# A mixture-of-experts feed-forward computed out of PSUM and handed over batch by batch, and int8 weights as three bf16 terms

**Profile.** The page is one execution under the profiler, slowest core; times in us unless marked ns, Lnnn a source line. Parts: engine busy times, 40 slices in busy tenths (PEclk is TensorE's granted clock), DMA queues, the critical chain, the costliest instruction groups (busy, mean ns, idle before and its releaser), DMA issues.

```text
span 695.6 us, 10762 instructions
## 1 busy us (share of the span) xinstructions
PE 554.5 (80%) x3879; PEld 442.0 (64%) x3879; DVE 461.8 (66%) x964; ACT 241.8 (35%) x430; POOL 318.9 (46%) x318
## 2 busy tenths in 40 slices
PE   3789899998987588776879999737669888489871
PEld 2666676787874466564668888625557777377651
DVE  4787775447353558787856888776665756557776
ACT  3355445222221445442112424312313333155530
POOL 6573311446639214545625875562623743611042
PEclk9999999999999689997759999855859999689996
DMA  9960000002200000000050441001000100000001
GB/s 169 307 158 24 24 2 1 24 1 69 69 1 24 22 1 1 1 1 24 0 129 24 107 129 46 9 15 46 1 0 2 45 1 1 0 1 1 2 18 45
DMA packets 9188, 26.87 MB, mean 39 GB/s; under 512 B 1968, under 2 KB 2736, under 8 KB 7856
## 3 DMA queue, kind: packets, MB, share of 16 engines
q1 hardware_dynamic: 9136, 26.19, 14.1%
HBM read 25.13 MB, written 1.05 MB: 38 GB/s over the span
## 4 chain that ended last, share of the span: by engine, by line
PE 47%; DVE 22%; POOL 13%; issue 13%; ACT 3%; DMA 0%; POOLq 0%; DVEq 0%; ACTq 0%
PE ps L583 12%; PE ps L614 7%; POOL arena L1412 4%; PE ps L394 3%; POOL wlo L1385 2%; PE ps L428 2%; PE ps L479 2%; PE ps L456 2%; POOL xn L1313 2%; DVE stats L1538 2%; PE ps L461 2%; PE ps L818 1%; POOL rstd L1297 1%; DVE x L2092 1%; PE ps L543 1%
## 5 line engine op out<-in xcount | busy, mean ns | idle before, releaser
L583 PE MATMUL ps<-arena,whi 128*128 128x512 f32 x464 | 168.0, 425 | 6.0 <-DVE tmpf L1820 4.0
L1412 POOL TENSOR_TENSOR arena<-tmpf,arena 128x512 fp32r<-128x512 f32 x58 | 76.8, 1326 | 154.7 <-ACT arena L971 154.7
L971 ACT ACTIVATE tmpf<-ps 128x512 f32<-128x512 f32 (+1 forms) x122 | 79.4, 651 | 150.5 <-PE ps L583 101.5
L583 PEld LDWEIGHTS ps<-arena,whi 128*128 128x128 f32 x464 | 94.8, 204 | 26.7 <-issue 4.4
L614 PE MATMUL ps<-whi,arena 128*128 128x256 f32 x464 | 95.4, 304 | 13.1 <-POOL arena L1412 13.1
L583 PE MATMUL ps<-arena,wlo 128*128 128x512 f32 x232 | 96.7, 417 | 0.0
L614 PEld LDWEIGHTS ps<-whi,arena 128*128 128x128 f32 x464 | 79.0, 201 | 19.6 <-POOL arena L1412 17.0
L614 PE MATMUL ps<-wlo,arena 128*128 128x256 f32 x232 | 67.9, 293 | 0.0
L1820 DVE SCALAR_TENSOR_TENSOR tmpf<-tmpf,ps 128x512 f32<-128x512 f32 x42 | 28.8, 686 | 49.5 <-ACT tmpf L971 36.9
L1297 POOL TENSOR_TENSOR rstd<-ve,half 128x2 f32<-128x2 f32 x32 | 23.4, 732 | 78.9 <-DVE ve L1547 72.6
L1385 POOL TENSOR_TENSOR wlo<-raww,whi 128x768 fp32r<-128x768 f32 x29 | 57.8, 1994 | 2.4
(11 more groups left out here) (251 smaller groups left out, 1197.2 us busy)
## 6 DMA issues: line engine op xcount, KB each, us to landing
raww<-in_wff SPq DMA_DIRECT2D x29, 384.0 KB, 3.0
rawk<-in_k SPq DMA_DIRECT2D x32, 128.0 KB, 7.2
rawk<-in_k SPq DMA_DIRECT2D x16, 256.0 KB, 4.8
x<-in_x SPq DMA_DIRECT2D x4, 256.0 KB, 8.4
ctx<-in_ctx SPq DMA_DIRECT2D x1, 1024.0 KB, 11.1
ctxT<-in_ctxT SPq DMA_DIRECT2D x1, 1024.0 KB, 10.1
out<-x SPq DMA_DIRECT2D x4, 256.0 KB, 2.3
cb<-in_cb SPq DMA_DIRECT2D x1, 640.0 KB, 12.1
```

The lines of the kernel that those rows point to most:

```text
L583: mm = pe.matmul(ps[:, bank, :], wt[:, w % WR, col + k * P:col + (k + 1) * P], xt[:, k, hh * HALF:(hh + 1) * HALF], start=n == 0, stop=n == 5)
L971: return nc.scalar.activation(out_, in_, func, **kw).then_inc(*tick)
L1412: nc.gpsimd.tensor_tensor(hlo[:, i % 3, :], tmpf[:, 2 + i % 2, :], hhi[:, i % 3, :].bitcast(F32), ALU.subtract).then_inc(*s.h_lo.tick(part ...
```

**Timings so far.**

| | before |
|---|---|
| median of three runs | 701.19 us (696.47 to 701.51) |
| the profiled execution | 697.52 us, span 695.6 us |
| TensorE matmul busy | 554.5 us (80%), 3,879 matmuls |
| VectorE busy | 461.8 us (66%) |
| ScalarE busy | 241.8 us (35%) |
| GpSimd busy | 318.9 us (46%) |
| mean granted TensorE clock | 0.890 |
| third feed-forward | about 465 to 600 us of the span |
| fourth attention | about 600 to 682 us of the span |

**Computes.**

```python
x = x + tanh(g_xattn[0]) * xattn0(layernorm(x), ctx)
x = x + tanh(g_ffn[0])   * ffn0(layernorm(x), ...)
x = x + tanh(g_xattn[1]) * xattn1(layernorm(x), ctx, ...)
x = x + tanh(g_ffn[1])   * ffn1(layernorm(x), ...)
x = x + tanh(g_xattn[2]) * xattn2(layernorm(x), ctx)
x = x + tanh(g_ffn[2])   * ffn2(layernorm(x), gate_w, w1, w2, w3, ws1, ws2, ws3)
x = x + tanh(g_xattn[3]) * xattn3(layernorm(x), ctx)
x = x + tanh(g_ffn[3])   * ffn3(layernorm(x), weight, bias)

def ffn2(x, gate_w, w1, w2, w3, ws1, ws2, ws3):      # 8 experts of hidden size 128, top 2, one shared
    xf = x.reshape(-1, 256)
    top_scores, sel_idx = top_k(sigmoid(xf @ gate_w.T), 2)
    routed = 0
    for k in range(2):
        xs = xf * top_scores[:, k][:, None]           # the score scales the token ahead of both products
        h = silu(einsum('td,ehd->teh', xs, w1)) * einsum('td,ehd->teh', xs, w3)
        routed += einsum('teh,te,edh->td', h, one_hot(sel_idx[:, k], 8), w2)
    return silu(xf @ ws1.T) * (xf @ ws3.T) @ ws2.T + routed

def xattn3(q, k, v):                                  # 8 heads, cut along the token axis
    qh, kh, vh = q.reshape(32, 32, 256), k.reshape(32, 32, 256), v.reshape(32, 32, 256)
    sm = softmax(einsum('bdm,bdn->bmn', qh, kh) / sqrt(32), axis=-1)
    return einsum('bmn,bcn->bcm', sm, vh)             # back to (4, 256, 256)

def ffn3(x, weight, bias):
    w_scale = clip(max(abs(weight), axis=1), 1e-8, None) / 127
    w_q = clip(round(weight / w_scale[:, None]), -128, 127)
    x_scale = maximum(max(abs(x), axis=2) / 127, 1e-12)
    x_q = clip(round(x / x_scale[..., None]), -128, 127)
    return einsum('bnd,od->bno', x_q, w_q) * x_scale[..., None] * w_scale + bias
```

**Patch.** In the third feed-forward ScalarE now takes two readings of the broadcast score from PSUM, a plain copy (`gate_w`) and its square. VectorE multiplies the gate by the copy into a buffer of its own (`gate_in`, in the space of `ctx`), of which ScalarE takes the tanh; the hidden product is formed from the gate and up results as they stand in PSUM and is multiplied by half the square at the end. The last batches' results, statistics, normalisation and splitting are issued one batch at a time, those of batch 0 among the last items. The int8 weights are multiplied by their scale and the gate of the last feed-forward, and the products are split into three bf16 terms; the last matmuls run over the three terms, and one vector operation for each 128 tokens multiplies by the token's scale and adds to x. The quantisation of the third batch of tokens and the last additions change their place in VectorE's order.

```diff
@@ -295,6 +292,10 @@
+def earlier_scaled(i, step=1):
+return next((j for j in range(i - step, -1, -step) if scaled_block(2, items[2][j][0]) is not None), None)
...
@@ -798,15 +799,16 @@
     pe.wait_ge(*s.wmx.at("w3"))
-    for o in range(2):
-        pe.matmul(ps[:, 4, o * P:(o + 1) * P], cf[:, C_ONE:C_ONE + P], wd3[:, o, :], start=o == 0, stop=True,
-                  skip_group_check=True)
-    for k in range(KC):
-        for o in range(2):
-            mm = pe.transpose(ps[:, 5, :].bitcast(BF16)[:, k * S + o * P:k * S + (o + 1) * P],
-                              w3q[:, o, k * P:(k + 1) * P], identb)
-    mm.then_inc(*s.pe_wT.tick("w3"))
-    bank_read[4] = bank_read[5] = s.wT.at("w3")
+    for n in range(3):
+        for k in range(KC):
+            for o in range(2):
+                at = n % 2 * 512 + k * S + o * P
+                mm = pe.transpose(ps[:, 4 + n // 2, :].bitcast(BF16)[:, at:at + P],
+                                  w3q[n][:, o, k * P:(k + 1) * P], identb)
+        if n:
+            mm.then_inc(*s.pe_wT.tick("w3", n))
+    bank_read[4] = s.wT.at("w3", 1)
+    bank_read[5] = s.wT.at("w3", 2)
...
@@ -916,16 +918,17 @@
             queries(b + 1, 3, 6)
-        if b == B - 1 and h in (0, 4):
+        if b == B - 1 and h in (2, 6):
             tokens3(h // 4)
-        if b == B - 1 and h in (2, 6):
-            products3(h // 4)
+        if b == B - 1 and h == 4:
+            products3(0)
     values(B - 1, 1)
+    products3(1)
+    spread_sums(B - 1, 1)
+def feed_forward3():
     tokens3(2)
-    spread_sums(B - 1, 1)
-def feed_forward3():
     products3(2)
...
@@ -947,10 +950,11 @@
         for k in range(KC):
-            mm = pe.matmul(ps[:, out_bank, 0:C], xqT[:, b % 2, k, t * P:(t + 1) * P], w3T[:, k, :],
-                           start=k == 0, stop=k == 1)
+            for n in range(3):
+                mm = pe.matmul(ps[:, out_bank, 0:C], xqT[:, b % 2, k, t * P:(t + 1) * P], w3T[:, n, k, :],
+                               start=k == 0 and n == 0, stop=k == 1 and n == 2)
         mm.then_inc(*s.pe_b.tick(7, b, t))
-        bank_read[out_bank] = s.v_step.at("y", b, t)
+        bank_read[out_bank] = s.x_done.at(7, b) if t else s.v_step.at("y", b)
...
@@ -1081,14 +1085,18 @@
             act.wait_ge(*s.pe_bc.at(part, i))
-            if i >= 2 and scaled(i - 2):
-                act.wait_ge(*s.u_done.at(part, i - 2))
-            act_op(tmpf[:, 4 + i % 2, :], ps[:, bank_of["bc", part, i], :], copy, s.bc_sb.tick(part, i))
+            if earlier_scaled(i) is not None:
+                act.wait_ge(*s.wg_done.at(part, earlier_scaled(i)))
+            act_op(gate_w, ps[:, bank_of["bc", part, i], :], copy, s.c_sb.tick(part, i))
+            if earlier_scaled(i, 2) is not None:
+                act.wait_ge(*s.h_done.at(part, earlier_scaled(i, 2)))
+            act_op(tmpf[:, 4 + i % 2, :], ps[:, bank_of["bc", part, i], :], ACT.Square,
+                   s.bc_sb.tick(part, i))
...
         if part == 2 and scaled(i):
-            act.wait_ge(*s.a1_done.at(part, i))
-            src = tmpf[:, 2 + i % 2, :]
+            act.wait_ge(*s.wg_done.at(part, i))
+            src = gate_in
         else:
...
@@ -1142,6 +1150,8 @@
             keys(3, K3_ITEMS.index(i), "k31")
+    if part == 2:
+        split_high3(0)
     high(n - 1)
...
@@ -1236,11 +1246,11 @@
-    split_high(0)
-    act.wait_ge(*s.pe_wT.at("w3"))
-    act_op(ws3, ps[:, 4, 0:C], copy, s.a_step.tick("ws3"), scale=tg[:, 7:8])
-    act_op(w3T.rearrange("p k o -> p (k o)"), ps[:, 5, 0:C].bitcast(BF16), copy, s.wT.tick("w3"))
-    split_high(1)
+    for n in (1, 2):
+        act.wait_ge(*s.pe_wT.at("w3", n))
+        act_op(w3T[:, 2 * n - 2:n + 1, :, :].rearrange("p n k o -> p (n k o)"),
+               ps[:, 3 + n, 0:(3 - n) * C].bitcast(BF16), copy, s.wT.tick("w3", n))
+    split_high3(1)
     for g in range(H3 // 2):
...
@@ -1394,6 +1404,12 @@
+def split_low3(b):
+    pool.wait_ge(*s.x_hi.at(b))
+    nc.gpsimd.tensor_tensor(split3(b)[1], xn[:, b, :, :], split3(b)[0].bitcast(F32),
+                            ALU.subtract).then_inc(*s.x_lo.tick(b))
 def feed_forward(part):
...
@@ -1406,6 +1422,8 @@
             normalise(4, 1)
+        if part == 2 and i == n - 2:
+            normalise(6, 0)
         pool.wait_ge(*s.h_hi.at(part, i))
...
@@ -1425,7 +1443,11 @@
     following = 2 * part + 2
-    if part != 1:
+    if part == 2:
+        split_low3(0)
+        normalise(6, 1)
+        split_low3(1)
+    if part == 0:
         normalise(following, 0)
...
@@ -1498,16 +1520,14 @@
 feed_forward(2)
-for b in range(B):
-    pool.wait_ge(*s.x_hi.at(b))
-    nc.gpsimd.tensor_tensor(split3(b)[1], xn[:, b, :, :], split3(b)[0].bitcast(F32),
-                            ALU.subtract).then_inc(*s.x_lo.tick(b))
+for b in range(2, B):
+    split_low3(b)
 pool.wait_ge(*s_b3.last())
...
     if b < B - 1:
-        pool.wait_ge(*s.q_done.at(7, b))
+        pool.wait_ge(*s.xn_done.at(7, b))
         nc.gpsimd.tensor_tensor(x[:, b * TB:(b + 1) * TB, :], x[:, b * TB:(b + 1) * TB, :],
...
@@ -1772,13 +1792,24 @@
         link(V.reciprocal(w_inv, wsc))
+        link(V.tensor_scalar(wsc, wsc, tg[:, 7:8], None, AL.mult))
     elif step == 1:
...
                                  AL.mult, AL.add))
-            link(V.tensor_scalar(wd3[:, o, :], ident, wsc[:, o:o + 1], None, AL.mult))
+        link(V.tensor_scalar(w3y, w3y, 1.5 * 2.0 ** 23, 127.0, AL.subtract, AL.min))
+    elif step == 2:
+        for o in range(2):
+            link(V.tensor_scalar(w3y[:, o * C:(o + 1) * C], w3y[:, o * C:(o + 1) * C], -128.0, wsc[:, o:o + 1],
+                                 AL.max, AL.mult))
     else:
-        to_int8(w3q.rearrange("p o c -> p (o c)"), w3y).then_inc(*s.wmx.tick("w3"))
+        rest = w3y.rearrange("p (o c) -> p o c", o=2)
+        for n in range(3):
+            ins = V.tensor_copy(w3q[n], rest)
+            if n < 2:
+                link(ins)
+                link(V.tensor_tensor(rest, rest, w3q[n], AL.subtract))
+        ins.then_inc(*s.wmx.tick("w3"))
...
@@ -1796,24 +1827,29 @@
         if part == 2 and i < n and scaled(i):
-            dve.wait_ge(*s.bc_sb.at(part, i))
+            dve.wait_ge(*s.c_sb.at(part, i))
             dve.wait_ge(*s.pe_g.at(part, i))
-            if i >= 2:
-                dve.wait_ge(*s.h_lo.at(part, i - 2))
-            V.tensor_tensor(tmpf[:, 2 + i % 2, :], ps[:, bank_of["g", part, i], :], tmpf[:, 4 + i % 2, :],
-                            AL.mult).then_inc(*s.a1_done.tick(part, i))
+            if earlier_scaled(i) is not None:
+                dve.wait_ge(*s.th_done.at(part, earlier_scaled(i)))
+            V.tensor_tensor(gate_in, ps[:, bank_of["g", part, i], :], gate_w,
+                            AL.mult).then_inc(*s.wg_done.tick(part, i))
...
         if part == 2 and scaled(i):
-            link(V.scalar_tensor_tensor(a, th, 1.0, a, AL.add, AL.mult))
+            V.scalar_tensor_tensor(th, th, 1.0, ps[:, bank_of["g", part, i], :], AL.add, AL.mult).then_inc(
+                *s.a1_done.tick(part, i))
+            wait_last(s.a1_done)
             dve.wait_ge(*s.pe_u.at(part, i))
-            V.tensor_tensor(th, ps[:, bank_of["u", part, i], :], c, AL.mult).then_inc(
+            V.tensor_tensor(th, ps[:, bank_of["u", part, i], :], th, AL.mult).then_inc(
                 *s.u_done.tick(part, i))
             wait_last(s.u_done)
-            V.scalar_tensor_tensor(a, a, 0.5, th, AL.mult, AL.mult).then_inc(*s.h_done.tick(part, i))
+            dve.wait_ge(*s.bc_sb.at(part, i))
+            if i >= 2:
+                dve.wait_ge(*s.h_lo.at(part, i - 2))
+            V.scalar_tensor_tensor(a, th, 0.5, c, AL.mult, AL.mult).then_inc(*s.h_done.tick(part, i))
             return
...
@@ -1841,6 +1877,8 @@
             add2(3)
+        if part == 2 and i == SECOND[part]:
+            hidden(i - 1)
...
@@ -1869,16 +1907,14 @@
-            ahead = i < n and scaled(i) and scaled(i - 1)
-            if ahead:
-                weighted_gate(i)
-            if i:
+            if i and i != SECOND[part]:
                 hidden(i - 1)
...
                 add(0)
+                statistics(6, 0)
+            weighted_gate(i)
+            if i == n - 1:
                 add(1)
-            if not ahead:
-                weighted_gate(i)
...
@@ -1894,9 +1930,13 @@
             keys(3, K3_ITEMS.index(i), "k32")
-        if part == 2 and i in (6, 8, 10):
+        if part == 2 and i in (6, 8, 10, 12):
             quantise_weights((i - 6) // 2)
-    for half in range(2):
+    if part == 2:
+        statistics(6, 1)
+        add(2)
+        add(3)
+    for half in range(2 * (part < 2)):
         if half:
...
@@ -2128,9 +2168,12 @@
         row_maxima3(*divmod(i, H3))
+        if i == 3:
+            statistics(6, 2)
         if i == H3 - 1:
...
     max_rows(6, 0)
+    statistics(6, 3)
     for i in range(B * H3):
...
@@ -2152,16 +2195,11 @@
         if b == B - 1:
-            if h == 1:
+            if h == 3:
                 quantise_tokens(1)
```

(88 more changed lines are left out.)

**Predicted.** The prediction took TensorE to carry most of the time where the change acts, though not always fed. It summed 701.2 - 7 - 4 - 9.5 - 2.5 + 4 = 682 us, range 674 to 692.

**Effect.** Faster: a run takes 3.3% less time than it did.

The changed kernel takes 676.96 us (median of four runs, 675.99 to 677.41) beside 700.68 us for the kernel before on the same chip: ratio 0.9673, 95% interval 0.9645 to 0.9701. On another chip the same pair gave 0.9729 (0.9660 to 0.9798). The spans of the two profiles are 695.6 and 675.6 us.

A forecast was written before the change was run, and what follows sets the result against it.

The forecast's parts named there:

- its first step: Third feed-forward: the weighted gate's own buffer ends its wait for GpSimd, returning 7 of TensorE's 10.9 us of idling.
- the last reciprocal: End of the kernel: moving the third quantisation behind VectorE's reciprocal, which began only at 679.22, gains 2.5 us.
- the handover: Boundary before the attention: batch 0 normalised and split during the last items gains 7.5 us, plus 2 for the clock.
- The start of the stage: Early third feed-forward: the fourth item's hidden product ahead of the token transposes gains 4 us of TensorE's waits.
- the clock: Boundary: TensorE's first 16 matmuls took 4.02 us, about twice their later pace; 2 us counted as gain.
- The costs: Statistics between row maxima, twelve transposes for four, three times the last products: about 4 us lost, partly paid by fusion.
- The rival forecast: Third feed-forward: Square reloads ScalarE's table twice per item, adding some 20 us, about 712 us; slower by over 1%: 0.03.

**Why the prediction was right in its time, and where its steps missed.**

The forecast, 682 us within 674 to 692, holds the 677 us measured, and the direction came true. That its sum came out near is in part luck: its first step named the wrong part of the change, a gain of 2.5 us for the last reciprocal did not arise, the handover brought 3.8 us of 9.5, and the places of the last feed-forward's steps, which brought some of the gain, stood nowhere in it. Lengths below called "the stages" run from the transposes of the first token weights of the third feed-forward to the end of the kernel: 214.6 us before, 194.3 and 194.9 in two profiles of the changed kernel.

**Main cause.** In the third feed-forward VectorE's program order closed a loop. The weighted gate of an item stood ahead of the hidden product of the item before it, and waited for a low half on GpSimd that itself came out of the hidden product held up one item earlier. The loop took 4.91 us an item in its steady stretch (2.74 for VectorE's gate and hidden product, 0.63 for ScalarE's high half, 1.30 for GpSimd's low half, the rest handovers), where TensorE needs 4.41. With nothing but VectorE's order turned round, buffers and waits as they were, the kernel before ran at a ratio of 0.9826 (0.9751 to 0.9901), and its feed-forward took 106.0 us for 119.2: 13.2 us, beside the 20 us by which the span shrank in the changed kernel. Of these 13.2 us, 3.2 lie at the start of the stage, where the fourth item's hidden product had also been moved ahead of token transposes, 4.8 between the first and the last of the 13 broadcasts of the second token half, and 5.3 behind the last broadcast. The Trainium skill, page "PSUM — Partial Sum Buffer", section "Engine vs sequencer instructions", says that the queues of ScalarE, VectorE and GpSimd "are strict FIFO", while matmuls start and complete in program order; the trace agrees, with a VectorE that waited 2.17 us on GpSimd ahead of a hidden product that started at once behind it.

**The step that failed: "a buffer of its own".** The prediction gave the gain to the gate's own buffer, so that it need not wait for GpSimd, and counted 7 of TensorE's 10.9 us of waits in the items (1.5 of which were for a weight split on GpSimd and a copy on ScalarE, outside that loop). With that wait put back into the changed kernel, its stages took 194.9 us, as without it. The wait is harmless once the hidden product stands ahead of the gate. The idle time that the prediction read, 19.9 us of VectorE on GpSimd, was a symptom: what had to be read was what stood behind the waiting instruction in its own queue. Whether the new buffer alone, in the old order, would also break the loop was not tried, nor the old order in the changed kernel. Between the first and the last of the 13 broadcasts the changed kernel gained 3.0 us (61.4 to 58.4 us), not 7; the order alone gained 4.8 (to 56.6 us). The rest came where the prediction had nothing: from the last broadcast to the transposes of the last weights it was 15.0 us before, 11.2 after and 9.7 with the order alone. TensorE's last down products waited 3.07 and 1.21 us there for GpSimd's low halves before, 2.17 after and 0.58 and 0.87 with the order alone, and the granted clock over that stretch was 0.77, 0.85 and 1.00.

**The start of the stage: right.** TensorE waited 2.86 us ahead of token transposes and 1.96 us ahead of a product early in the stage, and the forecast counted 4 us for putting the fourth item's hidden product ahead of the transposes. From the first token weights' transposes to the first expert item of the second token half it was 42.9 us before and 39.0 after, 3.9 less, and 39.7 with the order alone. The transposes of the fourth quantised batch wait 0.47 us for 2.86.

**The handover: mechanism right, mis-sized.** For normalising and splitting batch 0 during the last items the forecast had 7.5 us, the whole gap ahead of the attention's first query, and 2 us for the clock. The 7.5 us gap did go, but with the handover alone put back the changed kernel lost only 3.8 us. The statistics and normalisation of batch 0 are now ahead of the last items' low halves, so that a last down product waits 2.17 us for GpSimd, the clock falls behind it, and the feed-forward is 2.6 us longer than without; and the statistics of two batches lie among the row maxima, which costs 1.3 us. The clock gave nothing back: the granted clock from the first query to the first exponential rose from 0.78 to 1.00, but the stretch took 13.2 us for 12.9, with waits of 1.47 us for ScalarE's copies ahead of queries and of 1.06 us for VectorE ahead of the scores.

**The last reciprocal: wrong.** The forecast had 2.5 us for the quantisation of the third batch moved behind the attention's last reciprocal. Putting it back left the stages at 194.8 us for 194.9; 1.7 us moved from the tail into the attention. The quantisation has to be done on VectorE ahead of the end either way.

**What the prediction missed: the last schedule.** TensorE's token transposes of the last feed-forward stood among the scores of the last batch and waited for VectorE's quantised tokens, 4.0 us before. They are later now and wait for nothing there. With the old places of these steps put back the changed kernel lost 5.9 us (0.9823 for 0.9729), and TensorE waited 9.7 us for the quantised tokens. It is the same pattern as in the main cause, on another engine. Against the kernel before the gain is smaller: attention and tail together took 74.5 us before and 71.8 after.

**The costs: about right.** For two blocks of statistics among the row maxima, more transposes and three times the last products the forecast had 4 us. The three weight terms cost 1.7 us (with one term the stages took 193.2 for 194.9 us) and the statistics the 1.3 us that the 3.8 us of the handover already hold, 3.0 together. The 2.6 us that the handover cost the feed-forward stood nowhere in the forecast.

**The rival forecast (Square reloads ScalarE's table, 712 us) did not arise.** Square took 593 ns beside 598 for the plain copy, with 0.0 us idle ahead of it. Loads of the function table have rows of their own, and both kernels have three, one at the start and two between 230 and 239 us, none in the third feed-forward:

```profile
L975 ACT ACT_TABLE_LOAD x3 | 3.8, 1283 | 0.8 <-PEq L2317 0.7
```

The Trainium skill, page "ScalarE: Activation LUTs", section "Table sets: the hidden batching unit", names copy among the functions that every set has as filler, and prices a load of another set at about 2.7 us. The trace agrees on the first: Copy and Tanh alternate in the third feed-forward without a load. On the price it does not: the load at 231.83 us took 1.28 us, and the next operation started at 233.12.

The parts don't add up exactly: order 13.2, handover 3.8 and last schedule 5.9, less 1.7 for the terms, make 21.2, and the stages measured 19.7 to 20.3 less. The order was measured in the kernel before, the others in the changed kernel, where each acts beside the others; the remaining 1 to 1.5 us were not split further.

**What to carry to other kernels.**

When an engine waits, look at what stands behind the waiting instruction in its own queue and whether the awaited result depends on it: follow the chain from one instance of the instruction to the next, and compare its period (4.91 us here) with the work of the engine meant to be the limit (4.41 us). Putting work that is ready ahead of work that may wait cost no buffer and gave 13 us in the kernel before, where the whole change gives 20. Work handed over early must be priced with what it delays, here 7.5 us of gap for 3.8 us net.

**What the runs showed that was not expected.**

TensorE's clock fell behind a rather short wait. Busy time of TensorE (first figure behind the length of the window) and granted clock (the 1.00, 0.87, 0.50, 0.78 after the busy times) in the changed kernel around the wait of 2.40 us that ended at 561.09 us:

```profile
556.00:560.00 4.00, 2.68 (x16) 2.01 (x15) 3.91 (x3) 1.46 (x3) 2.96 (x2) 1.00 0.00 0
560.00:562.00 2.00, 0.91 (x3) 0.78 (x4) 1.92 (x4) 0.00 (x0) 0.00 (x0) 0.87 0.00 0
562.00:564.00 2.00, 2.00 (x8) 1.62 (x7) 1.30 (x3) 0.88 (x2) 0.00 (x0) 0.50 0.00 0
564.00:566.00 2.00, 2.00 (x13) 1.90 (x13) 1.93 (x3) 0.29 (x2) 1.29 (x1) 0.78 0.00 0
```

TensorE is busy all of the 2 us from 562 us on, at a granted clock of 0.50, that is the level of 1.2 GHz. From the broadcast ahead of the wait to the next one it was 8.64 us for the usual 4.41, so the 2.40 us wait cost 4.2 us; measured again, the clock was 0.50 as well from 565 to 567 us, behind a wait of 2.42 us that ended at 563.48; behind a wait of 1.00 us that ended at 540.75 the clock stayed at 1.00 and the item took 5.70 us. And kernels with the same instructions up to the third feed-forward reached it at times up to 4.7 us apart, 481.3 and 486.0 us, so that effects of 2 us could be read only from stage lengths, which agreed within 0.1 us in most cases and within 0.6 us at worst where the same kernel was measured twice.
